# Spectral convolution of a MetaFormer block: every pass in half-array column tiles by source parity

## The edit

Every pass uses the form that j = 0 had: each matmul of 128 columns and 258 moving columns becomes two of 64 columns and 256 moving columns, one for each source parity, into the two halves of the same bank. The moving operand takes the two filter rows in the order that puts each output parity into place, so ACT empties a bank with one 128-partition copy instead of two 64-partition copies.

```diff
-                    if n % NJ == 0:
-                        act.activation(u_conv[:, k % 2, b2], conv_ps[b2][:, 0:2 * P].rearrange("c (p a) -> c p a", p=2), ACT.Copy,
-                                       scale=f_scale[:, k:k + 1]).then_inc(conv_copied[b2], 1)
-                        continue
-                    for src in range(2):
-                        half = slice(C * src, C * src + C)
-                        c = conv_ps[b2][half, :]
-
-                        first, stride = ((1, NCOL), (NCOL, 1 - NCOL))[src]
-                        c = bass.AP(c.tensor, c.offset + first, [c.ap[0], [stride, 2], [1, P]])
-                        last = act.activation(u_conv[half, k % 2, b2], c, ACT.Copy, scale=f_scale[half, k:k + 1])
-                    last.then_inc(conv_copied[b2], 1)
+                    act.activation(u_conv[:, k % 2, b2], conv_ps[b2][:, 0:2 * P].rearrange("c (p a) -> c p a", p=2), ACT.Copy,
+                                   scale=f_scale[:, k:k + 1]).then_inc(conv_copied[b2], 1)
...
-                        if j == 0:
-
+                        for j2 in range(j + 1):
+                            lag = P * (j - j2)
                             for e, (u, part) in enumerate(((u_hi, 0), (u_hi, 1), (u_lo, 0))):
                                 for src in range(2):
-                                    h = filt_h[:, k, src, part, 2 - src:2 - src + P]
+                                    h = filt_h[:, k, src, part, lag + 2 - src:lag + 2 - src + P]
                                     h = bass.AP(h.tensor, h.offset, [h.ap[0], [(1, -1)[src] * 2 * HLEN + src, 2], [1, P]])
                                     last = pe.matmul(conv_ps[b2][C * src:C * src + C, 0:2 * P].rearrange("c (p a) -> c p a", p=2),
-                                                     u[:, NJ * bp, b2, src], h, start=(e == 0), stop=(e == 2))
-                            last.then_inc(conv_done[b2], 1)
-                            continue
-                        for j2 in range(j + 1):
-                            c0 = 1 + P * (j - j2)
-                            for e, (u, part) in enumerate(((u_hi, 0), (u_hi, 1), (u_lo, 0))):
-                                h = filt_h[:, k, :, part, c0:c0 + NCOL]
-                                last = pe.matmul(conv_ps[b2][:, 0:2 * NCOL].rearrange("c (t a) -> c t a", t=2),
-                                                 u[:, NJ * bp + j2, b2].rearrange("s p c -> s (p c)"), h,
-                                                 start=(j2 == 0 and e == 0), stop=(j2 == j and e == 2))
+                                                     u[:, NJ * bp + j2, b2, src], h,
+                                                     start=(j2 == 0 and e == 0), stop=(j2 == j and e == 2))
                         last.then_inc(conv_done[b2], 1)
```

More of the change, by code:

```diff
@@ L35 @@
 TAP_HALVES = (range(0, 5), range(5, 9))
-NCOL = P + 1
 WARM_UP = 9
```

## The computation

```python
x = x + _L0_conv_ref(_ln_c(x), ...)        # deformable 3x3 convolution, gathers by learned offsets
t = _to_tokens(x)                          # (4, 1024, 64)
t = t + _L0_ffn_ref(_ln_t(t), ...)
# in _L0_ffn_ref, for K = 16 filters phi and both signs:
U_plus  = irfft(rfft(phi) * rfft(u))[:, :sl]           # causal convolution along the tokens
U_minus = irfft(rfft(phi) * rfft(u * sgn))[:, :sl] * sgn
out = einsum('btkd,k,kde->bte', U_plus, s, Mpp) + einsum('btkd,k,kde->bte', U_minus, s, Mpm)
```

## Baseline

| what | value |
|---|---|
| time, median of 3 runs | 550.8 us (549.88 to 551.97) |
| profiled execution | 553.92 us, span 552.1 us |
| PE busy (4444 matmuls) | 437.8 us, 79% |
| ACT busy (597 instructions) | 263.5 us, 48% |
| POOL busy (295 instructions) | 330.0 us, 60% |
| copies of `u_conv` for j > 0 (L640) | 384, 468 ns each, 179.9 us |
| copies of `u_conv` for j = 0 (L631) | 64, 470 ns each, 26.9 us |
| 128-column convolution matmuls (L852) | 1728, 356.8 us busy, 1.3 us of idle time before them |
| granted clock over the span | 0.886 |

### Profiler output for the unedited kernel

How to read it: one execution, slowest core, us unless ns; L and a number is a source line. 1 busy time by engine, 2 the same in 40 slices (tenths; PEclk the granted TensorE clock), 3 DMA queues, 4 the chain that set the end, 5 groups by cost and what they waited for, 6 DMA issues and landing times.

```text
span 552.1 us, 10983 instructions
## 1 busy us (share of the span) xinstructions
PE 437.8 (79%) x4444; PEld 333.4 (60%) x4444; DVE 312.0 (57%) x755; ACT 263.5 (48%) x597; POOL 330.0 (60%) x295
## 2 busy tenths in 40 slices
PE   4838832329564996699989999966999599989997
PEld 3415422318453775477858777866677377867775
DVE  4979657585848574837483554897565736040000
ACT  3113411105330886167736555543688076735554
POOL 1006778878877778777877787878878771000000
PEclk9877975559886999699989999997999699989999
DMA  6958899423223322323333323332332331000000
GB/s 153 174 171 257 259 272 346 122 88 95 87 87 106 96 87 87 105 87 96 95 105 90 106 77 98 96 93 91 97 105 86 98 97 39 2 10 1 2 1 10
DMA packets 46543, 57.61 MB, mean 104 GB/s; under 512 B 16555, under 2 KB 36915, under 8 KB 46494
## 3 DMA queue, kind: packets, MB, share of 16 engines
q0 software_dynamic: 13824, 37.77, 22.5%
q1 hardware_dynamic: 25781, 16.70, 10.9%
q10 hardware_dynamic: 6888, 2.46, 2.4%
HBM read 54.59 MB, written 6.78 MB: 111 GB/s over the span
## 4 chain that ended last, share of the span: by engine, by line
POOL 53%; PE 19%; issue 15%; DVE 5%; DMA 4%; SPq 2%; ACT 0%; POOLq 0%
POOL G L262 53%; PE bank L852 13%; PE bank L865 3%; DMA corner_table<-padded 2%; DMA off_bias<-in_L_conv_mask_b_dram 1%; PE bank L885 1%; DMA padded<-n_uT 1%; SPq L222 1%; SPq L226 1%; DMA G<-corner_table,idx 1%; DVE G L437 0%; PE bank L875 0%; PE bank L802 0%; PE bank L792 0%; DVE sil L450 0%
## 5 line engine op out<-in xcount | busy, mean ns | idle before, releaser
L262 POOL DMA_INDIRECT G<-corner_table,idx x288 | 327.4, 1137 | 128.3 <-issue 87.4
L640 ACT ACTIVATE u_conv<-bank,f_scale 64x256 f32<-64x256 f32 x384 | 179.9, 468 | 94.7 <-PE bank L852 88.4
L852 PE MATMUL bank<-filt,u_hi 128*128 128x258 f16 x1152 | 199.7, 274 | 1.3 <-ACT u_conv L640 0.7
L852 PE MATMUL bank<-filt,u_lo 128*128 128x258 f16 x576 | 157.1, 273 | 0.0
L437 DVE TENSOR_TENSOR G<-G,wts 128x2304 f32<-128x2304 f32 x32 | 82.0, 2562 | 78.8 <-DMA G<-corner_table,idx 78.8
L852 PEld LDWEIGHTS bank<-filt,u_hi 128*128 128x128 f16 x1152 | 104.1, 96 | 35.0 <-issue 12.2
L865 PE MATMUL bank<-u_conv,mixw 128*64 128x128 f32 (+1 forms) x1280 | 86.3, 266 | 0.5 <-issue 0.5
L865 PEld LDWEIGHTS bank<-u_conv,mixw 128*64 128x64 f32 x1280 | 61.7, 142 | 21.4 <-issue 21.0
L852 PEld LDWEIGHTS bank<-filt,u_lo 128*128 128x128 f16 x576 | 55.2, 96 | 9.5
L813 PE MATMUL bank<-ident_swap,u_tok 128*128 128x128 f32 x32 | 10.0, 403 | 60.8 <-DVE u_lo L472 60.8
L813 PEld LDWEIGHTS bank<-ident_swap,u_tok 128*128 128x128 f32 x32 | 6.2, 242 | 64.0 <-DVE u_lo L472 63.1
(11 more groups left out here) (157 smaller groups left out, 400.3 us busy)
## 6 DMA issues: line engine op xcount, KB each, us to landing
filt<-filter_rows SPq DMA_DIRECT2D x16, 514.0 KB, 9.6
G<-corner_table,idx POOLq DMA_INDIRECT x288
corner_table<-padded SPq DMA_DIRECT2D x8, 544.5 KB
mixw<-in_x_dram SPq DMA_DIRECT2D x2, 512.0 KB, 5.7
filt<-in_L_ffn_M_phi_plus_dram SPq DMA_DIRECT2D x8, 128.0 KB, 6.0
filt<-n_L_ffn_M_phi_minus_dram ACTq DMA_DIRECT2D x8, 128.0 KB, 6.3
padded<-n_uT SPq DMA_DIRECT2D x16, 64.0 KB
out_dram<-o_sb ACTq DMA_DIRECT2D x8, 128.0 KB, 1.9
```

Source lines behind the costliest of these rows:

```text
L262: pool.indirect_dma_start(G[:, k, tap, :], None, table[bp], bass.IndirectOffsetOnAxis(ap=idx[:, q % 2, k, tap:tap + 1], axis=0)).then_inc( ...
L640: last = act.activation(u_conv[half, k % 2, b2], c, ACT.Copy, scale=f_scale[half, k:k + 1])
L852: last = pe.matmul(conv_ps[b2][:, 0:2 * NCOL].rearrange("c (t a) -> c t a", t=2), u[:, NJ * bp + j2, b2].rearrange("s p c -> s (p c)"), h, ...
```

## Timing with the edit

New time over old: 0.9871, so faster.

The changed kernel took 543.88 us (median of 4 runs, 541.83 to 545.28) against 550.74 us for the kernel before, run beside it: a ratio of 0.9871 with a 95% interval of 0.9826 to 0.9915, 6.9 us less.

The account below looks back on a forecast made before the run. GpSimd's gathers were taken to bound the kernel to about 416 us, TensorE the last 115 us. Savings of 30 x 0.26 = 7.8 us plus 0.5, less unevenness, about 7.3 us, gave 543.5 us (539.5 to 549).

Parts of the forecast that it names:

- change of width: TensorE, pass 7: 0.21 and 0.17 us of "issue" idle time where 128-column and 64-column tiles meet.
- The tail: From the start of pass 6 to the end, TensorE hardly idles; its filter price sets the last 115 us.
- the gathers on GpSimd: Up to about 416 us the chain of waits runs through these, untouched by the change; they bound the early passes.
- price of a filter: TensorE, pass 7: 24 convolution pairs at 0.11 us plus a 0.47 us mix, 3.11 instead of 3.37 us, saving 0.26.
- Thirty filters: Passes 6 and 7 have 32 filters, the last two of pass 6 give theirs back: 30 x 0.26 = 7.8 us.
- unevenness: Passes 6 and 7: an unspecified deduction from 7.8 plus 0.5 us, leaving about 7.3 us saved.
- the last copy: ACT, end of a pass: one copy of 0.47 us instead of two, counted as 0.5 us saved.
- the token chain on VectorE: End of pass 6, behind 483.73 us: has its own length, so the last two filters there save nothing.
- ACT was off the path: ACT's copies are waited for almost nowhere; halving them is worth nothing by itself except at a pass's end.
- The way to the other side: TensorE: 48 matmuls in a row expose loads, a pair costs 0.12 us, 672 pairs add 6.7 us; about 555 us.

## Review

### Why the prediction was right

**The main cause.** On TensorE, the convolution and the mix alternate 16 times in a pass. The change gives both the same tile width, 64 columns, and TensorE no longer loses time between them: a filter of the last pass takes 3.09 us instead of 3.37. That it is the equal width, and neither ACT's single copy nor the half-array convolution, was shown by changing one thing at a time. With equal widths a filter takes 3.09 us (both 64) or 3.13 us (both 128, the convolution as before and only the mix widened, half of the mix's matmuls left out); with unequal widths it takes 3.37 us (128 and 64) or 3.41 us (64 and 128). Unequal widths cost (3.37 + 3.41 - 3.09 - 3.13) / 2 = 0.28 us a filter, and the width of the convolution by itself nothing: 3.37 + 3.13 is 6.50, and so is 3.09 + 3.41.

**What is lost at a change of width.** In the runs with equal widths the first weight load of the mix starts 0.11 us before its first matmul, while the last matmuls of the convolution still stream. With unequal widths it starts only together with its own matmul, after 0.20 to 0.21 us in which the load path stands idle, and the next convolution's load does the same on the way back. The Trainium skill, TensorEngine Tiling (Array Packing), section Key Properties, says "Mode switching requires drain". These traces agree, with 0.11 to 0.12 us lost before the mix and 0.14 to 0.21 us after it.

**The tail decides.** The prediction took the time from the last two passes alone, since the gathers on GpSimd bound everything before. From the start of pass 6 to the end it measured 7.2 us less (115.4 to 108.2), and the medians 6.9 us less; the forecast was 7.3 us. The early passes have the shorter filters too, but the gathers do not move with that: from the first to the last of 288 gathers it is 413.9 us before and 411.8 us after, and 412.6 to 414.0 us in four further kernels, with no regard to tile widths.

**The price of a filter was sized a little low.** The forecast took 0.11 us for a pair of convolution matmuls and 0.47 us for the mix from the first block of a sequence, where both had 64 columns already, and came to 3.11 us and a saving of 0.26. The 0.47 us are the way from the mix at 351.28 us to the next convolution in the kernel before:

```profile
351.75 0.39 PE L844 MATMUL bank<-filt,u_hi 128*64 128x256 f16 x4
```

Measured are 2.65 us for the 24 pairs and 0.43 us for the mix, 3.085 us, a saving of 0.29.

**Pass 6 gave less than its share.** Thirty filters were counted, 14 of them in pass 6, the last pass but one, and the forecast then took off a round 1 us for unevenness, which no row backed. Pass 7 gave 4.6 us: 3.74 in 13 steps from filter to filter, 0.2 in its first two filters, whose convolutions follow each other with no mix between, and 0.7 at the end, the last copy included. Pass 6 gave 2.6 us where 14 times 0.26 are 3.6. From one mix to the next, nine of its fifteen steps are 0.27 to 0.29 us shorter, but five are only 0.03 to 0.06 us shorter, and the last is 0.15 us longer. In these five, TensorE does hosted 128-column matmuls, which turn values of the deformable convolution or tokens, between a mix and the next convolution. Before, these had the width of the convolution behind them, which started 0.11 us after the last of them; after, they differ in width from both neighbours, and the convolution starts 0.20 us after it. Such a step has two changes of width in either kernel. The first four rows are the kernel before (pass 2, which reads as many source blocks; in pass 6 it is 0.11 us too), the last two the changed kernel in pass 6:

```profile
242.43 0.27 PE L793 MATMUL bank<-ident_swap,V 128*64 128x128 f32 x1
242.54 0.60 PE L792 MATMUL bank<-ident_swap,V 128*128 128x128 f32 x4
242.98 0.27 PE L793 MATMUL bank<-ident_swap,V 128*64 128x128 f32 x1
243.09 0.39 PE L852 MATMUL bank<-filt,u_hi 128*128 128x258 f16 x2
...
445.89 0.27 PE L782 MATMUL bank<-ident_swap,V 128*64 128x128 f32 x1
446.09 0.41 PE L833 MATMUL bank<-filt,u_hi 128*64 128x256 f16 x4
```

The last step of pass 6 ends with the token chain on VectorE, which from the last reciprocal to the start of pass 7 took 7.4 us in both kernels, as the forecast had it. At the measured price, thirty filters and the last copy would have given 9.2 us (30 x 0.29 + 0.5); 2.0 us of that are missing, where the forecast took off 1.0, and its price was 0.9 too low. That these two errors cancelled, and the forecast came within 0.4 us, is luck; that the gain would come from the change of width in the last two passes is not.

**ACT was off the path, as forecast.** Its busy time fell by 90 us (263.5 to 173.3). The kernel before with the single copy alone still took 3.37 us a filter, and its last two passes became only 0.5 us shorter, by the last copy; its time was 550.51 us beside 552.04, a ratio of 0.9968 (0.994 to 0.9996). The changed kernel with the two copies put back took 545.79 us, 0.9898 of the time before.

**The way to the other side did not come.** It was that 48 matmuls in a row would not hide their loads and a pair would cost 0.12 us. The pairs ran at 0.11 us: two 64-column loads run side by side, at 109 ns each where a 128-column load took 96 ns. The Trainium skill, TensorEngine Tiling (Array Packing), section Restrictions and Gotchas, says that column tiling excludes the fast weight load. That a load half as wide takes longer here agrees with it, though no run shows that this is the reason. The load stayed hidden under the stream all the same.

### What to carry to other kernels

Where TensorE alternates between two kinds of matmul, read the weight-load rows at the seam: a load that starts with its own matmul, behind a bit of "issue" idle time, instead of one slot ahead of it, is time that no busy share shows and that a common tile width can take away. Price it from a stretch of the same trace where both kinds already have one width, count only the seams of the stage that sets the end, look at the width of every matmul that is hosted there, and expect nothing from an engine that is merely relieved off the path.

### What the runs showed of the hardware beyond that

The cost of a change of width is not tied to the narrow tile or to the order: a wide mix after a half-array convolution cost as much as the other way round (3.41 us a filter against 3.37). And the mix doesn't care which way its columns are used: four 128-column passes took 0.44 us where eight 64-column passes, two side by side, took 0.43.

Nor is it 64 columns as such that costs. The hosted work of the deformable convolution has single 64-column matmuls among its 128-column ones, and in the kernel before, the 128-column matmul behind such a one starts 0.11 us after it (242.43 to 242.54 us and 242.98 to 243.09 us in the rows of hosted work above), as it does behind one of its own width. Pairs of 64 columns behind such a single one start 0.20 us after it (445.89 to 446.09 us). Time was lost where matmuls of the whole array and pairs of 64 columns, side by side in its two halves, meet. No run takes the pairing and the number of columns apart by itself.
